# One record per token for the expert stage: merged row and residual, one load queue, roots on GpSimd

### What is the reference?

```python
x = x + attention(layernorm(x))          # 16 heads, 4 key/value groups, rope, alibi, tanh cap, causal
n = layernorm(x)
logits = einsum('bsd,ed->bse', n, router_w)
top1_w, top1_idx = max(softmax(logits)), argmax(softmax(logits))
w_q = clip(round(weight / 0.5), -1, 1) * scale[:, None]
for e in range(32):
    y = einsum('bsi,oi->bso', n, w_q * expert_masks[e])
    out = where(top1_idx == e, y * top1_w, out)
x = x + out
layernorm(x): (x - mean) / sqrt(var + 1e-5)
```

### What does the change do?

A row in DRAM now has 1028 floats: normed token, gate, expert, token number twice, and the unnormed token from column 516 on. The array of `x1` and everything that read or wrote it are gone. Batch 0's rows are put together in a tile `early_rows` by two DMAs (a copy from `acc`, and the stored `x1`), batch 1's attention output is added straight into the upper half of `late_rows`, and each token is sent by one indirect DMA. SP now issues both the rows and the masks of the expert stage, in the order of use. There are 18 mask buffers, at other places than before. The square root of ACT and the reciprocal of DVE become one power on POOL. The output bias is added earlier in batch 0, one weight split comes a unit later in head 15, and batch 0's slots are computed in head 31 instead of head 30.

```diff
-ROW = D + 4
+ACC, X1 = D + 4, D + 4
+ROW = X1 + D
...
-    (L2_HEAD + 2, 2): [("lt", 1)], (L2_HEAD + 2, 4): [("pick", 0)], (L2_HEAD + 2, 6): [("rk", 0), ("slots", 0)],
+    (L2_HEAD + 2, 2): [("lt", 1)], (L2_HEAD + 2, 4): [("pick", 0)], (L2_HEAD + 3, 2): [("rk", 0), ("slots", 0)],
...
-        found[2] = w_of("v", (h + 1) // REP)
+        found[3 if h == LN_HEAD + 1 else 2] = w_of("v", (h + 1) // REP)
...
+        free = [[e0 + 8192 * i for i in range(3)], [base, base + 8192], [after, after + 8192, second, second + 8192],
+                [early_at + 8192 * i for i in range(4)], [e1 + 8192], [e2 + 8192 * i for i in range(4)]]
...
-            for t in range(NT):
-                sp.dma_start(x1_back[t][:, :], x1_token_rows[:, t]).then_inc(x1_back_in[t], 16)
+            sp.wait_ge(numbered, 1)
+            sp.wait_ge(route, ROUTED[1])
+            sp.dma_start(early_rows[:, :, 0:ACC], acc[:, 0:NT, :]).then_inc(acc_copied, 16)
+            sp.dma_start(early_rows[:, :, X1:ROW], x1_token_rows).then_inc(early_in, 16)
...
+            load_masks(len(free[0]))
+            sp.wait_ge(acc_copied, 16)
+            load_masks(len(free[1]))
+            sp.wait_ge(bank_read, EMPTIED[JOB[(HEADS, "out", NT - 1)]])
             sp.dma_start(scale_t[:, :], scale).then_inc(scale_in, 16)
...
-            sp.wait_ge(x1_sent[1], 16 * NT)
-            for i in range(ROW_BUFS):
-                sp.dma_start(x1_in[i][:, :], x1_d[i * P:(i + 1) * P]).then_inc(x1_landed[i], 16)
-            for e in range(e + 1, E):
-                load_mask(e)
+            load_masks(len(free[2]))
+            sp.wait_ge(rows_sent[0], 16 * NT)
+            load_masks(len(free[3]))
+            sp.wait_ge(bank_filled, JOB[LOGITS_JOB[3]] + 1)
+            load_masks(len(free[4]))
+
+            def load_rows(e):
+                i = e % ROW_BUFS
+                if e >= ROW_BUFS:
+                    sp.wait_ge(y_added, e - ROW_BUFS + 1)
+                    sp.wait_ge(idx_set, e - ROW_BUFS + 1)
+                sp.dma_start(row_in[i][:, :], rows_d[e * P:(e + 1) * P]).then_inc(row_landed[i], 16)
+
+            sp.wait_ge(rows_sent[1], 16 * NT)
+            for e in range(ROW_BUFS):
+                load_rows(e)
+            load_masks(2)
+            for e in range(E):
+                if e + ROW_BUFS < E:
+                    load_rows(e + ROW_BUFS)
+                if loaded[0] < E:
+                    load_masks(1)
...
-            def root(i, step, tiles=slice(0, NT)):
-                act.wait_ge(ln_step, step)
-                f(rs[i][:, 1, tiles], rs[i][:, 0, tiles], ACT.Sqrt).then_inc(ln_root, 1)
...
-            apply_mask(0)
...
-                dve.wait_ge(x1_landed[i], 16 + 16 * (e // ROW_BUFS))
...
-                                       in1=x1_in[i][:, :], op0=ALU.mult, op1=ALU.add).then_inc(y_added, 1)
+                                       in1=row_in[i][:, X1:ROW], op0=ALU.mult, op1=ALU.add).then_inc(y_added, 1)
...
-            dve.wait_ge(rows_sent, 16 * TILES)
-            for e in range(1, ahead):
+            dve.wait_ge(rows_sent[1], 16 * NT)
+            for e in range(ahead):
                 apply_mask(e)
...
+            def root(i, step, tiles=slice(0, NT)):
+
+                pool.wait_ge(ln_step, step)
+                p.tensor_tensor(rs[i][:, 1, tiles], rs[i][:, 0, tiles], minus_half[:, :].to_broadcast(
+                    [P, tiles.stop - tiles.start]), ALU.pow).then_inc(ln_root, 1)
...
-            pool.wait_ge(l2_normed, NT)
-            for t in range(NT):
+                                     ).then_inc(rows_sent[t // NT], 16)
+
+            pool.wait_ge(rows_cleared, 16 * ((SLOTS + B * T) // CLEARED))
+            pool.wait_ge(route, ROUTED[1])
+            pool.wait_ge(acc_copied, 16)
+            pool.wait_ge(early_in, 16)
+            for t in range(6):
+                send_row(t)
+            root(3, STEPS_3[0] - 4, slice(0, 4))
+            for t in range(6, NT):
                 send_row(t)
...
-            for t in range(NT):
-                pool.wait_ge(x1_back_in[t], 16)
-                send_x1(t, x1_back[t][:, :])
+            root(3, STEPS_3[1] - 4, slice(4, NT))
...
-            for t in range(NT, TILES):
-                send_x1(t, acc[:, t, 0:D])
```

More of the change, by code:

```diff
@@ L1 @@
 from contextlib import ExitStack
+import itertools
 import numpy as np
@@ L169, in w_done @@
     return JOB[(batch * H + n // 2 * 2 * REP, "v", NT // 2 - 1)] + 1
-MASK_BUFS, EARLY_MASKS, ROW_BUFS, Y_BANKS, Y_BUFS = 16, 5, 6, 4, 4
+ROW_BUFS, Y_BANKS, Y_BUFS = 6, 4, 4
 def block_kernel(nc, x, w, wo, bo, cosines, sines, negslopes, reach_near, reach_far, ident_in, token_in, past_in,
-                 expert_ids_in, earlier_in, empty_rows, router, weight, scale, masks, rows_d, x1_d, x1_token_d, out):
+                 expert_ids_in, earlier_in, empty_rows, router, weight, scale, masks, rows_d, x1_token_d, out):
     ctx = ExitStack()
@@ L197, in sem @@
             return ctx.enter_context(nc.semaphore(name))
-        acc = sb("acc", [P, TILES, ROW])
+        acc = sb("acc", [P, TILES, ACC])
         ident = sb("ident", [P, P])
         ones = sb("ones", [P, 1])
+        minus_half = sb("minus_half", [P, 1])
         tokens = sb("tokens", [P, TILES, 2])
@@ L275, in block_kernel @@
         wv_lo = at(probs_end + 4096, "wv_lo", [P, 2, DC, DH], F32R)
[L277 to L284, removed]
+        early_at = e0 + 3 * 8192
+        early_rows = at(early_at, "early_rows", [P, NT, ROW])
         weight_t = at(e1, "weight_t", [P, DC * D])
@@ L288, in block_kernel @@
         place[0] = e2
+        late_rows = sb("late_rows", [P, NT, ROW])
         late_logits_t = sb("late_logits_t", [E, 512])
-        late_rows_at = place[0]
-        late_rows = sb("late_rows", [P, NT, ROW])
+        scale_t = sb("scale_t", [P, D])
         row_in = [sb(f"row_in{i}", [P, ROW]) for i in range(ROW_BUFS)]
-        x1_in = [sb(f"x1_in{i}", [P, D]) for i in range(ROW_BUFS)]
         row_t = sb("row_t", [P, 2, D])
@@ L297, in block_kernel @@
         odd = sb("odd", [P, 1])
[L298 to L307, removed]
+        after = place[0]
+        second = base + NT * ACC * 4
+        free = [[e0 + 8192 * i for i in range(3)], [base, base + 8192], [after, after + 8192, second, second + 8192],
+                [early_at + 8192 * i for i in range(4)], [e1 + 8192], [e2 + 8192 * i for i in range(4)]]
+        assert after + 2 * 8192 <= end
+        mask = []
+        for offset in itertools.chain(*free):
+            mask.append(at(offset, f"mask{len(mask)}", [P, DC * D]))
         n_masks = len(mask)
@@ L338, in block_kernel @@
         route, route_exp = sem("route"), sem("route_exp")
-        x1_back_in = [sem(f"x1_back_in{i}") for i in range(NT)]
-        rows_sent = sem("rows_sent")
-        x1_sent = [sem(f"x1_sent{i}") for i in range(B)]
+        acc_copied, early_in = sem("acc_copied"), sem("early_in")
+        rows_sent = [sem(f"rows_sent{i}") for i in range(B)]
         weight_in, weight_step = sem("weight_in"), sem("weight_step")
@@ L344, in block_kernel @@
         row_landed = [sem(f"row_landed{i}") for i in range(ROW_BUFS)]
-        x1_landed = [sem(f"x1_landed{i}") for i in range(ROW_BUFS)]
         weighted, idx_set = sem("weighted"), sem("idx_set")
@@ L417, in _ @@
                     load_wo(h)
-                for u in (1, -1, 2, 4):
+                for u in (1, -1, 2, 3, 4):
                     if u in hooks and hooks[u] + 1 < NW:
@@ L439, in _ @@
             sp.wait_ge(x1_stored, 16)
-            for t in range(NT):
-                sp.dma_start(x1_back[t][:, :], x1_token_rows[:, t]).then_inc(x1_back_in[t], 16)
-            sp.dma_start(scale_t[:, :], scale).then_inc(scale_in, 16)
-            for e in range(EARLY_MASKS):
-                load_mask(e)
[L445 to L454, removed]
-            sp.wait_ge(x1_sent[1], 16 * NT)
-            for i in range(ROW_BUFS):
-                sp.dma_start(x1_in[i][:, :], x1_d[i * P:(i + 1) * P]).then_inc(x1_landed[i], 16)
-            for e in range(e + 1, E):
-                load_mask(e)
+            sp.wait_ge(numbered, 1)
@@ new lines, in _, with load_masks @@
+            sp.wait_ge(route, ROUTED[1])
+            sp.dma_start(early_rows[:, :, 0:ACC], acc[:, 0:NT, :]).then_inc(acc_copied, 16)
+            sp.dma_start(early_rows[:, :, X1:ROW], x1_token_rows).then_inc(early_in, 16)
+            loaded = [0]
+            def load_masks(n):
+                for e in range(loaded[0], loaded[0] + n):
+                    load_mask(e)
+                loaded[0] += n
+            load_masks(len(free[0]))
+            sp.wait_ge(acc_copied, 16)
+            load_masks(len(free[1]))
@@ L843, in _ @@
             for half in range(2):
-                root(0, STEPS_0[half] - 5, slice(4 * half, 4 * half + 4))
                 act.wait_ge(ln_step, STEPS_0[half])
@@ L872, in _ @@
                 if a < 4:
-                    norm(late_rows[:, a, 0:D], acc[:, NT + a, 0:D], 3, a, l2_normed)
```

(69 more changed lines are left out.)

47 lines of the change are left out of this document (13 added, 34 removed).

### What does the profiler show before the change?

One profiled execution on the slowest core, in us unless ns is written; L12 is line 12 of the kernel. 1 busy time (PEld: TensorE's weight loads), 2 busy tenths in 40 slices (PEclk: granted clock), 3 DMA queues, 4 the chain that ended last, 5 costly groups with the idle time before them and its releaser, 6 DMA issues. The chain is left out here.

```text
span 1268.2 us, 15984 instructions
## 1 busy us (share of the span) xinstructions
PE 1133.2 (89%) x5519; PEld 899.1 (71%) x5519; DVE 935.7 (74%) x1267; ACT 660.7 (52%) x878; POOL 857.8 (68%) x832
## 2 busy tenths in 40 slices
PE   5969999999999998889999999999999887295996
PEld 4758888878888886687888887887787664142443
DVE  6657888875888887648888887688786776554672
ACT  3446666654665677445656666467676463110110
POOL 1498787884788785579788888386775456643453
PEclk9979999999999999889999998999899997689998
DMA  5022323214222200010200001000000058699851
GB/s 183 18 83 84 117 99 119 84 28 164 83 85 92 84 26 17 17 27 16 96 26 17 17 26 26 26 18 17 26 17 10 9 218 314 257 377 416 315 168 43
DMA packets 44143, 122.53 MB, mean 97 GB/s; under 512 B 6295, under 2 KB 6679, under 8 KB 39456
## 3 DMA queue, kind: packets, MB, share of 16 engines
q1 hardware_dynamic: 30448, 93.55, 21.1%
q10 hardware_dynamic: 8496, 15.34, 3.5%
q0 software_dynamic: 5120, 12.63, 2.6%
HBM read 106.77 MB, written 44.17 MB: 119 GB/s over the span
## 5 line engine op out<-in xcount | busy, mean ns | idle before, releaser
L1353 POOL TENSOR_TENSOR psums<-psums,probs 128x512 f32<-128x512 f32 (+3 forms) x256 | 263.1, 1028 | 82.4 <-ACT probs L737 67.1
L734 ACT ACTIVATE probs<-probs 128x1024 f32<-128x1024 f32 (+1 forms) x160 | 155.9, 974 | 180.2 <-DVE probs L997 179.0
L1043 DVE SCALAR_TENSOR_TENSOR acc<-work,rinv,acc 128x512 f32<-128x512 f32 x256 | 185.7, 745 | 38.3 <-PE work L482 37.7
L1003 DVE TENSOR_TENSOR p_lo<-probs,p_hi 128x1024 fp32r<-128x1024 f32 (+1 forms) x160 | 191.2, 1195 | 23.9 <-ACT p_hi L747 23.4
L747 ACT ACTIVATE p_hi<-probs 128x1024 fp32r<-128x1024 f32 (+1 forms) x160 | 155.1, 969 | 76.3 <-POOL probs L1343 56.4
L737 ACT ACTIVATE probs<-probs 128x1024 f32<-128x1024 f32 (+1 forms) x160 | 156.2, 976 | 5.1
L480 PE MATMUL score_ps<-q_hi,k_hi 128*128 128x512 f32 (+3 forms) x384 | 134.7, 351 | 11.2 <-POOL k_lo L1331 10.7
L480 PE MATMUL work<-wo_hi,ctx_hi 128*128 128x512 f32 x256 | 112.5, 440 | 30.9 <-DVE acc L1043 12.0
L480 PE MATMUL work<-xt_hi,w_hi 128*128 128x512 f32 x320 | 130.6, 408 | 10.1 <-DVE rope_b L975 4.6
L480 PE MATMUL ctx_ps<-p_hi,v_hi 128*128 128x512 f32 (+3 forms) x384 | 132.4, 345 | 5.2 <-DVE p_lo L1003 5.0
L481 PE MATMUL ctx_ps<-p_lo,v_hi 128*128 128x512 f32 (+3 forms) x384 | 135.1, 352 | 0.0
(11 more groups left out here) (153 smaller groups left out, 2471.5 us busy)
## 6 DMA issues: line engine op xcount, KB each, us to landing
mask<-masks_dram SPq DMA_DIRECT2D x32, 1024.0 KB, 12.5
rows_scratch<-empty_rows_dram SPq DMA_DIRECT2D x12, 1032.0 KB, 6.0
x_scratch<-empty_rows_dram SPq DMA_DIRECT2D x12, 1024.0 KB, 8.1
w_in<-w_dram SPq DMA_DIRECT2D x45, 256.0 KB, 2.7
row_in<-rows_scratch ACTq DMA_DIRECT2D x32, 258.0 KB, 9.1
wo_in<-wo_dram SPq DMA_DIRECT2D x32, 256.0 KB, 2.7
x_in<-x_scratch ACTq DMA_DIRECT2D x26, 256.0 KB, 10.0
acc<-x_dram SPq DMA_DIRECT2D x8, 256.0 KB, 5.7
```

The lines of the kernel that those rows point to most:

```text
L734: f(probs[:, s, 0:w_], probs[:, s, 0:w_], ACT.Tanh, scale=1.0 / (TANH_CAP * DH ** 0.5)).then_inc(tanhed, 1)
L1003: v.tensor_tensor(p_lo[:, s, 0:w_], probs[:, c % P_SLOTS, 0:w_], p_hi[:, s, 0:w_].bitcast(F32), ALU.subtract).then_inc(p_split_lo, 1)
L1043: v.scalar_tensor_tensor(out=tile, in0=work[:, i % 2, :], scalar=rinv[:, t:t + 1], in1=tile, op0=ALU.mult, op1=ALU.add).then_inc(bank_read, 1)
L1353: p.tensor_tensor(sums, sums, a, ALU.add).then_inc(p_added, 1)
```

### How long did it take before?

| what | value |
|---|---|
| time, median of 3 runs | 1266.36 us (1266.19 to 1268.8) |
| the profiled execution, its own time | 1270.05 us |
| its span in the profile | 1268.2 us |
| busy share: PE, DVE, ACT, POOL | 89%, 74%, 52%, 68% |
| DMA, mean over the span | 97 GB/s, 122.53 MB |
| mask load, 1024 KB, median from issue to landing | 12.5 us |
| row load `row_in`, 258 KB, median from issue to landing | 9.1 us |
| `x1` load `x_in`, 256 KB, median from issue to landing | 10.0 us |

### What happened to the run time?

New time over old: 0.9667, so faster.

The changed kernel takes 1224.31 us (median of 4 runs, 1223.27 to 1226.27) against 1266.28 us (1265.32 to 1268.8): the ratio is 0.9667, with a 95% interval of 0.9649 to 0.9686, some 42 us less. The span of the profiled execution is 1222.8 us against 1268.2 us, 45.4 us less. That is some 3 us more than the medians give, as the profiled execution of the kernel before took 1270.05 us, 3.8 us above its median; what follows divides these 45.4 us.

A forecast was written before the change was run, and what follows sets the result against it. PE was taken as the limit in the 32 heads, a chain of last scatter, first row load and PE in the tail. The savings, 17 + 4 + 1 + 1 = 23 us, gave 1243 us, range 1235 to 1256.

The forecast's parts named there:

- the moved bias and weight splits change little in the heads: In the 32 heads: PE is the limit, so the moved splits were expected to change little; no time was forecast.
- The roots: Tail's chain and start: ACT's 1.28 us table load goes with the square root, 1 us; the start gives about 1 us.
- The start: Start of the kernel, with two roots as well: about 1 us saved.
- The last scatter and the first row load: Tail: row load falls from 10.81 to about 5 us, scatter of 2.77 us grows by about 2; 4 us saved together.
- 17 of 21.7 us come back: First twelve experts: 68.1 us against 46.5 at the later pace; loads in order of use return 17 of 21.7 us lost.
- the shortfall of DMA: Expert stage: an expert asks for 440 GB/s, DMA gives 416; some 14 masks there at the start should mostly cover it.

### Why was the prediction wrong?

The prediction was 1243 us, with a range of 1235 to 1256; the kernel took 1224.31 us. The direction was right, and of 42 us that came 23 were forecast.

**The main cause.** In the profiled pair 45.4 us were saved: 25.2 until the last head's softmax sums, of which 22.4 in the heads, for which the prediction had no term, and 19.8 in the expert stage. In the heads, POOL splitting the rotated q and k ahead of the last sums and not behind them took 5.4 us off alone (1262.84 against 1268.22 us), and with one weight split of head 15 a unit later 12.9 us (1255.32 us). Within the expert stage, counted from its first multiply, one queue in the order of use took 7.7 us off (156.2 to 148.5) and one merged row for each token 10.8 us more (148.5 to 137.7), the last with the same number of masks ahead on both sides. Counted from the issue of the last scatter of rows to the end of the kernel, the order took 14.5 us off (171.2 to 156.7), the merging 4.3 more (156.7 to 152.4), and three more masks loaded ahead cost 4.9 (152.4 to 157.3). With the order alone the kernel took 1253.34 us against 1268.64.

**The step that failed: that the moved bias and weight splits change little in the heads, since PE is the limit there.** The heads became 22.4 us shorter (958.6 to 936.2). The step named the splits of the weights and did not look at those of the rotated q and k, which moved as well. PE was 89% busy over the span, and this mean hid the heads in which it was not the limit. Where a new key group begins, POOL did three additions to the sums before the split that PE needed next; the page of the kernel before had it in one row, 11.2 us idle ahead of the first product of the scores, 10.7 of it for `k_lo`, and the sum left that row out. In head 15 ACT stood 9.8 us in front of a weight split with other work behind it. The sum had no term for this at all; 14.1 us of the heads' time is measured for the two edits together.

**A gap on PE was priced without the clock.** The later weight split in head 15 shortened PE's wait by 3 us (4.6 to 1.6) and the kernel by 7.5 us (1262.84 to 1255.32). In the 50 us around it the granted clock was 0.86, in part at the level of 1.2 GHz, and with the gap shortened 0.97. The 3 us of gap were worth more than twice their length. The difference of the clock over these 50 us, an estimated 5.5 us at full speed, is enough for the rest, though it was not tested apart.

**The roots.** Forecast: 1 us for a table load on the tail's chain, 1 us at the start. The load of 1.28 us is gone from the chain of the changed kernel, as forecast. With the two roots inside the heads alone moved to POOL the kernel took 1260.92 us, 0.9933 to 0.9979 of before. The interval at head 26 is 2.6 us shorter, the length of the two table loads that ACT no longer does there. The Trainium skill, page "ScalarE: Activation LUTs", section "What ACT_TABLE_LOAD costs", gives about 1283 ns for a load; the trace before agrees, with 1.28 us. These roots inside the heads had no term either.

**The start.** It came out at 2.8 us, forecast 1, but the same stretch, 92.4 us before and 89.6 after, lies between 90.2 and 94.0 us in other kernels in which it is unchanged, so little can be claimed. Two opposite effects can be read in it. The eight bias additions no longer stand in POOL's queue in one block at the end of head 0, where PE had waited 9.92 us for the output weight's split and now waits 3.79. And four of them now run beside DVE's small steps of the first normalization, which take 1.2 us each and not 0.16. Neither was run by itself.

**The last scatter and the first row load: 4 us saved together.** The row load fell from 10.81 to 4.49 us, as forecast. The scatter did not grow by 2 us but by 12.3, from 2.77 to 15.08. Three of the mask loads ahead of it are a large part of that: with 11 masks ahead and not 14 it took 8.85 us. So the pair cost 6.0 us where 4 were to be saved. The order of loads by itself did save them: with it alone the first multiply came 8.2 us after the last scatter of rows was issued, and before 15.0. The arithmetic between the last sums and the last scatter became 6.4 us shorter (46.0 to 39.7), and so the stretch came out even, 61.0 to 60.6. Little of these 6.4 us can surely be put down to the change: in the kernel with only the two roots inside the heads moved, which leaves this arithmetic as it was, it took 40.9 us, and the mean granted clock from the last sums to the first multiply was 0.79 there and 0.65 in the kernel before.

**The expert stage: 17 of 21.7 us come back.** 19.8 us came, so the term was nearly right in size. The reason given was the order of use. In the stage itself it explains less than half: 7.7 us are the order's, 10.8 the merging's and about 1.3 the three masks more. But the order also brought the first multiply closer to the last scatter, by 6.7 us, and the merging moved it away again, as the last scatter of the longer rows took 8.85 us. Stage and way to it together, where the prediction had 17 + 4 = 21 us, the order took 14.5 us, the merging 4.3, and the masks gave 4.9 back: 13.9. The reason holds for the larger part, and the sum is short because of the scatter. The forecast also took the masks loaded ahead for what covers the shortfall of DMA. The last three of them are not worth having: with three fewer the stage was 1.3 us longer and started 8.2 us sooner after the last sums (52.4 against 60.6 us), 6.2 of them by the last scatter, and the kernel took 1217.71 us, a ratio of 0.9588 (0.9567 to 0.9609) where the changed kernel has 0.9667.

**What stays open.** Some 8 us of the heads' 22.4 are not covered by the edits to POOL's order and head 15. The power on POOL explains 2.6 at head 26. Between the sums 11 and 12, near the other root, the kernel with both edits took 29.2 us, 1.7 more than before, and the changed one 26.7; the roots moved alone gave 26.8 there, so they may account for it. The interval between the last two sums is 3.1 us shorter for a reason that was not tested (batch 0's slots and scatters moved there, among other things). Why merging fills DMA sooner was read from the traces; that the stage is shorter with it was measured. The shares of order, merging and masks are single profiles, in which the stretch ahead of the stage differs by up to 5 us with the clock.

### What carries over to other kernels?

Before a moved instruction is called harmless, look for the page's rows in which the limiting engine idles for the thing that it feeds, and add to the gap what the clock loses after it. In a queue that is served in order, what is needed next has to be asked for next: masks far ahead of their use went with later rows behind them (6.5 us of stage) and with longer scatters on another queue beside them (8.85 to 15.08 us). When DMA is full in a stage, ask when it becomes full: with data in one record the stage has no second scatter to wait for. And measure a stage from a point ahead of the waits that the edit moves: from its first multiply the merging seemed worth more than the order (10.8 and 7.7 us), from the last scatter of rows it was worth less (4.3 and 14.5 us).

### What did the runs show of the hardware?

GpSimd held VectorE up. In the changed kernel's start (start, duration, engine, line, operation, tiles, count, idle time before):

```profile
18.96 1.16 DVE L945 TENSOR_TENSOR rs<-rs 128x4 f32<-128x4 f32 x1 [1.20 <-POOL rs L1293]
20.16 1.21 DVE L946 SCALAR_TENSOR_TENSOR rs<-rs 128x4 f32<-128x4 f32 x1
21.40 1.21 DVE L947 SCALAR_TENSOR_TENSOR rs<-rs 128x4 f32<-128x4 f32 x1
22.65 1.22 DVE L948 SCALAR_TENSOR_TENSOR rs<-mean_var,rs 128x4 f32<-128x4 f32 x1
```

```profile
18.83 5.01 POOL L1378 TENSOR_TENSOR acc<-acc,bo_t 128x512 f32<-128x512 f32 x4
```

and in the kernel before, where POOL stood still:

```profile
17.87 0.16 DVE L959 TENSOR_TENSOR rs<-rs 128x4 f32<-128x4 f32 x1
18.07 0.16 DVE L960 SCALAR_TENSOR_TENSOR rs<-rs 128x4 f32<-128x4 f32 x1
18.26 0.16 DVE L961 SCALAR_TENSOR_TENSOR rs<-rs 128x4 f32<-128x4 f32 x1
18.46 0.16 DVE L962 SCALAR_TENSOR_TENSOR rs<-mean_var,rs 128x4 f32<-128x4 f32 x1
```

An operation on four numbers in each partition took as long as one of POOL's 128x512 additions, 5.01 / 4 = 1.25 us, and they went in step. POOL's additions were not slowed: one of them takes 1.28 to 1.29 us here, and 1.26 to 1.30 us in the block at the end of head 0 of the kernel before. The Trainium skill, page "SBUF — State Buffer", section "Who interferes with whom", says that a VectorE instruction with two SBUF inputs contends with a GpSimd instruction that reads SBUF, and that it is the order of issue that decides which of them is blocked. The trace agrees: POOL's first addition started at 18.83 us, DVE's first step at 18.96 us, and DVE was the one that waited.

The power on POOL took 1.02 us for 128x4 numbers, where ACT's root and DVE's reciprocal took 0.21 and 0.18 us: as an operation it is slower. What it gave here is the table loads that it spares ACT.

The last of eight indirect scatters, issued over some 12 us, took 15.08 us from issue to landing with 14 masks asked for ahead of it, and 8.85 us with 11, for the same rows of 1028 floats; before the change, with 11 masks ahead and rows of 516 floats, it took 2.77 us. The time to landing of one and the same transfer depends on what else is on its way.
